# A third row-score bank, paid for with the bank of transpositions

## The chip, the cores and the metric

The kernel runs on one core of one Trainium2 chip. The metric is the device time of one launch in microseconds (us): 605.98 in the median of three runs before the change (604.44 to 607.40).

## The reference, cut to what matters

Eight sequences of 512 tokens with 128 channels go through two blocks. Both are modulated by a small conditioning vector. The first has a gated recurrence and a feed-forward part, the second causal attention with 16 heads of 8 channels and another feed-forward part. The change touches the attention:

```
sim = einsum('bhid,bhjd->bhij', q, k) / sqrt(hd)
sim = where(causal_mask, neg, sim)
sim_max = max(sim, axis=-1)
exp_sim = exp(sim - sim_max)
denom = sum(exp_sim, axis=-1) + exp(denom_bias)
out = (exp_sim / denom) @ v
```

The maximum of each query is needed before the exponential. The kernel therefore computes the scores twice: once with queries on the partitions, to take the maxima (row scores), and once transposed, with keys on the partitions, where the maxima are subtracted by extra rows of the product (column scores), so that the exponentials can be weighed with v directly.

## The kernel before, in words

The 16 heads of a sequence are taken in 4 groups of 4 heads. A group has 9 row units and 9 column units (k from 0 to 8); each fills one PSUM bank of 128 x 512 in f32. Over eight sequences there are 32 groups, called G = 0 to 31 here; g is the number inside the sequence, 0 to 3.

The order of the work is written out by hand. Time is cut into slots; a loop body has 40 slots (`PERIOD`), and a sequence goes through 200 of them, so up to five sequences are in work at once, each 40 slots behind the one before. Each engine's program is made by its own function `stage(b, q, T)`, which says what the engine does for sequence b at its slot T. In a slot the engine's program calls it for the youngest sequence first and the oldest last. Every engine takes its instructions strictly in that order and meets the others by semaphores.

- Row unit k of group g stands at T = 106 + 10 g + k (`T_ROW`). TensorE computes it (L780 to L791), VectorE takes the maxima from the bank (L1040 to L1055). There are two row banks; before it writes a unit, TensorE waits until VectorE has read the unit two places earlier (L783).
- After a group's ninth unit GpSimd splits the maxima into three bf16 parts, `max_parts` (L497), at T = 116 + 10 g (`T_MAX`). Its four small steps stand behind what else GpSimd has in that slot. In slot 36 of the loop body that is the normalisation of the youngest sequence (`T_RMS`, L538 to L550).
- Three slots later, at T = 119 + 10 g (`k == 3`), TensorE transposes the parts (L845 to L851) into the bank `turn`, ScalarE copies them to SBUF (L710 to L717), and SyncE issues four small loads that put them into the q stack (L421 to L433). In the loop body's slots this is 39 for g = 0, 9 for g = 1, 19 for g = 2, 29 for g = 3.
- Column unit k of a group stands at T = 126 + 10 g + k (`T_COL`), the exponentials on ScalarE behind it. There are two column banks.
- `weigh` (L808) multiplies the exponentials of two groups with v, in five bursts at T = 139, 141, ..., 147 (and 20 later), into `pv_bank`. ScalarE copies the bank at T = 148 (`o_copied`, L719 to L722), TensorE transposes the copy at T = 150 into `turn` (L855 to L862), VectorE divides by the denominators at T = 151 (`o_norm`, L1056 to L1072).
- In slot 38 TensorE also has the last product of the oldest sequence (`T_KV1`, L925, by the helper L738) and in slot 39 the transposition of the youngest but one (`T_HC1`, L888, by the helper L732), both called in the order of sequences described above.

All eight PSUM banks are in use: two row banks, two column banks, `pv_bank`, `front`, `end` and `turn`.

Of the kernel before, what the change touches and what calls it, by code (L numbers as in the profile page):

```python
# [5 lines left out]
ALU = mybir.AluOpType  # L6
# [5 lines left out]
NB = 8  # L12
# [108 lines left out]
def build(nc, x, w_in, w_norm, b_in, w_x, b_x, w_dt, b_dt, w_out, b_out, f0, c0T, wmod0,  # L121
# [3 lines left out]
    with ctx:  # L125
# [3 lines left out]
        def bank(name):  # L129
            return ctx.enter_context(nc.psum_tensor(name, [P, 512], F32))  # L130
# [93 lines left out]
        o_ch = sb("o_ch", [P, L])  # L224


        row_bank = [bank(f"row_bank{n}") for n in range(2)]
        col_bank = [bank(f"col_bank{n}") for n in range(2)]
        pv_bank = bank("pv_bank")
        front = bank("front")  # L230
        end = bank("end")
        turn = bank("turn")
        turn_b = turn[:, :].bitcast(BF16)


        names = """c_loaded w_loaded w_zero pool_zero pool_const vec_const vec_fill c_tanh_done c_silu_done
# [19 lines left out]
        def floor0(count):  # L256

            return max(count, 0) if isinstance(count, int) else count
# [13 lines left out]
        def tiles(t):  # L272
            return t.rearrange("p (t c) -> p t c", t=NT)
# [4 lines left out]
        def group_at(T, start):  # L278


            if 0 <= T - start < PERIOD:
                return (T - start) // SLOTS, (T - start) % SLOTS
            return None, None

        def half_at(T, start):

            if 0 <= T - start < PERIOD:
                return (T - start) // (2 * SLOTS), (T - start) % (2 * SLOTS)
            return None, None

        def blocks(t):
            return t.rearrange("p (n c) -> p n c", c=HP)
# [25 lines left out]
        def _(sp):  # L318
# [46 lines left out]
            def stage(b, q, T):  # L365
# [19 lines left out]
                for n, (store, stack) in enumerate(((T_STORE_Q, T_STACK_Q), (T_STORE_K, T_STACK_K))):  # L385
# [30 lines left out]
                    elif T == stack:  # L416
                        for half in range(2):
                            load(by_half(k_stack[HALF * half:HALF * (half + 1), q], half),
                                 k_dram[q].rearrange("j d (t s) l -> s (j d) t l", s=2)[half],
                                 "stacks_loaded")  # L420
                g, k = group_at(T, T_MAX)  # L421
                if k == 3:

                    G = NG * b + g
                    sp.wait_ge(s["max_loaded"], 16 * HG * G)
                    stand_alone(sp, G)
                    sp.wait_ge(s["max_copied"], G + 1)
                    stand_alone(sp, G)
                    for head in range(HG):
                        pair, half = head // 2, head % 2  # L430
                        n = PARTS * NQ * pair
                        load(q_stack[KA + PARTS * half:KA + PARTS * (half + 1), q, 2 * g + pair, :],
                             max_rows[n:n + PARTS * NQ, g % 2, HP * half:HP * (half + 1)], "max_loaded")  # L433
# [178 lines left out]
        def _(act):  # L612
# [35 lines left out]
            def stage(b, q, T):  # L648
# [58 lines left out]
                    second_part(0, b)  # L707
                if T == T_PART2_K:
                    second_part(1, b)
                g, k = group_at(T, T_MAX)  # L710
                if k == 3:

                    G = NG * b + g
                    act.wait_ge(s["max_loaded"], floor0(16 * HG * (G - 1)))
                    act.wait_ge(s["max_ps"], G + 1)
                    nc.scalar.activation(max_rows[:, g % 2], turn_b[0:2 * PARTS * NQ, 0:P],
                                         ACT.Copy).then_inc(s["max_copied"], 1)  # L717
# [10 lines left out]
        def _(pe):  # L728
            def turn4(src, dst, done):

                for t in range(NT):
                    mm = pe.transpose(dst[:, P * t:P * (t + 1)], src[:, t], ident[:, :])  # L732
                mm.then_inc(s[done], 1)
# [22 lines left out]
            for j, (n, k) in enumerate(((0, 4), (1, 1), (1, 4), (0, 3), (1, 0), (1, 3))):  # L756
# [5 lines left out]
            pe.transpose(end[0:2 * S, 0:D], w_in_sb[:, 0:2 * S], ident[:, :]).then_inc(s["w_turn_ps"], 1)  # L762
            pe.wait_ge(s["w_turn_done"], 1)
            pe.matmul(pv_bank[:, 0:2 * S], w_turned[:, :], w_xdt[:, :], start=True, stop=True)
            pe.matmul(turn[0:2 * S, 0:1], w_xdt[:, :], b_uzg[0:2 * S, :],
                      start=True, stop=True).then_inc(s["w_fold_ps"], 1)
            pe.wait_ge(s["vec_const"], 1)
            pe.wait_ge(s["mod_ready"], 1)
# [11 lines left out]
            def row_unit(b, q, g, k):  # L780

                G = NG * b + g
                pe.wait_ge(s["row_read"], floor0(NU * G + k - 1))  # L783
                dst = row_bank[(g + k) % 2]
                for n, (pair, i, c0) in enumerate(ROW_UNITS[k]):
                    for half in range(2):
                        t, size = 2 * g + pair, HP * (i + 1)
                        pe.matmul(dst[HP * half:HP * (half + 1), c0:c0 + size],  # L788
                                  q_stack[0:KA, q, t, HP * i:HP * (i + 1)], k_stack[0:KA, q, 2 * t + half, 0:size],
                                  start=(n == 0), stop=False, skip_group_check=True)  # L790
                mask(dst, [c0 // HP + i for _, i, c0 in ROW_UNITS[k]], mask_row, "row_ready")  # L791
# [16 lines left out]
            def weigh(b, q, h, burst):  # L808

                if burst == 0:  # L810
                    pe.wait_ge(s["o_copied"], 2 * b + h)
                pe.wait_ge(s["exp_done"], NU * (NG * b + 2 * h + 1) + min(2 * burst + 2, NU))
                for i in BURST_TILES[burst]:
                    for j in range(4):
                        unit, c0 = PROB_AT[j % 2, i]
                        mm = pe.matmul(pv_bank[32 * j:32 * (j + 1), HP * i:L], v_aug[:, q, i, 4 * h + j, :],  # L816
                                       probs[:, j // 2, unit, c0:c0 + L - HP * i], start=(i == 0),
                                       stop=(burst == NBURST - 1), skip_group_check=True)
                mm.then_inc(s["pv_step"], 1)
# [10 lines left out]
            def stage(b, q, T):  # L830
# [11 lines left out]
                g, k = group_at(T, T_COL)  # L842
                if k is not None and k < NU:
                    col_unit(b, q, g, k)
                g, k = group_at(T, T_MAX)  # L845
                if k == 3:
                    G = NG * b + g
                    pe.wait_ge(s["o_norm"], floor0(2 * b + g // 2 - 1))
                    pe.wait_ge(s["max_split"], G + 1)
                    stand_alone(pe, G)  # L850
                    pe.transpose(turn_b[:, 0:P], max_wide[:, :], identb[:, :]).then_inc(s["max_ps"], 1)  # L851
# [4 lines left out]
                if k == 2:  # L856

                    n = NG * b + 2 * h + 4
                    pe.wait_ge(s["max_copied"], min(n, NG * NB) if isinstance(n, int) else n)
                    pe.wait_ge(s["o_norm"], 2 * b + h)  # L860
                    pe.wait_ge(s["o_copied"], 2 * b + h + 1)
                    turn4(tiles(o_heads[:, :]), turn, "turn_ready")  # L862
                if T == T_HN:
                    pe.wait_ge(s["k_full"], b)
                    pe.wait_ge(s["hn_done"], b + 1)
# [68 lines left out]
        def _(dve):  # L934
# [54 lines left out]
            for n in range(2):  # L989
# [3 lines left out]
            nc.vector.tensor_copy(w_turned[:, :], end[0:2 * S, 0:D]).then_inc(s["w_turn_done"], 1)  # L993
            dve.wait_ge(s["w_fold_ps"], 1)
            nc.vector.tensor_copy(w_in_sb[:, 0:2 * S], pv_bank[:, 0:2 * S]).then_inc(s["w_scaled"], 1)
            nc.vector.tensor_scalar(b_xdt[0:S, :], turn[0:S, 0:1], b_xdt[0:S, :], None, ALU.add)\
                .then_inc(s["w_scaled"], 1)
            nc.vector.tensor_scalar(b_xdt[S:2 * S, :], turn[S:2 * S, 0:1], b_xdt[S:2 * S, :], 0.5, ALU.add,
                                    ALU.mult).then_inc(s["w_scaled"], 1)
            dve.wait_ge(s["w_scaled"], 8)  # L1000
            dve.wait_ge(s["vec_fill"], 10)
# [36 lines left out]
            def stage(b, q, T):  # L1038
                g, k = group_at(T, T_ROW)
                if k is not None and k < NU:  # L1040
# [2 lines left out]
                        dve.wait_ge(s["max_split"], floor0(G - 1))  # L1043
                    dve.wait_ge(s["row_ready"], NU * G + k + 1)
                    stand_alone(dve, G)
                    src, dst = row_bank[(g + k) % 2], row_max[:, g % 2]
                    if k < NU - 1:
                        for pair, i, c0 in ROW_UNITS[k]:
                            op = nc.vector.tensor_reduce(dst[:, pair, i:i + 1], src[:, c0:c0 + HP * (i + 1)],  # L1049
# [6 lines left out]
                if k == 3:  # L1056

                    n = 2 * b + h
                    dve.wait_ge(s["turn_ready"], n + 1)
                    heads = turn[:, :].rearrange("p (t h c) -> p t h c", t=NT, c=16)  # L1060
                    nc.vector.tensor_tensor(denom[:, :, :], heads[:, :, :, HD],
                                            over(exp_bias[:, 2 * HG * h:2 * HG * (h + 1)]), ALU.add)\
                        .then_inc(s["denom_step"], 1)
# [107 lines left out]
```

## Time and profile before

| | |
|---|---|
| median of three runs | 605.98 us (604.44 to 607.40) |
| the profiled execution | 604.39 us |
| its span in the profile | 602.6 us |
| TensorE matmul busy | 498.4 us (83%) |
| VectorE busy | 378.1 us (63%) |
| ScalarE busy | 292.0 us (48%) |
| GpSimd busy | 243.5 us (40%) |
| mean granted TensorE clock | 0.922 of full |

The profile records one execution. PE is TensorE, PEld its weight loads, DVE VectorE, ACT ScalarE, POOL GpSimd, SP SyncE. L788 is line 788 of the kernel, often the line of a helper. A tile's name stands for all its buffers. Idle time before an instruction is shown with what ended it; "issue" means that nothing which the profile shows was waited for. A chain of waits is followed back from the last instruction.

### The profile page before, as it was taken

The page shows a single profiled execution, that of the slowest core. Times are in us where ns is not written, and L with a number is a line of the kernel's source. Part 1 is how long each engine was busy: PE and PEld are TensorE (multiplying, and loading weights), DVE is VectorE, ACT ScalarE, POOL GpSimd, SP SyncE. Part 2 cuts the span into 40 slices and gives each one's busy share as a digit, 9 for nine tenths or more (in the row PEclk, how much of TensorE's full clock was granted, in tenths as well). Part 3 has the DMA queues.
Part 4 walks back from the last instruction along what each step waited for, and adds up shares of the span by engine and source line. Part 5 has one row for each costly group of instructions (what it writes and reads, how often), then busy time and mean ns, then how long its engine had stood idle before and what let it go on. Part 6 is the DMA issues. An engine that isn't in the chain of part 4 may idle for free.

```text
span 602.6 us, 15519 instructions
## 1 busy us (share of the span) xinstructions
PE 498.4 (83%) x5692; PEld 302.2 (50%) x5692; DVE 378.1 (63%) x1050; ACT 292.0 (48%) x523; POOL 243.5 (40%) x377
## 2 busy tenths in 40 slices
PE   6878539678888898889688989798989896899795
PEld 3657326254535454455345554555456453555464
DVE  6554452677746786688657775787487764867322
ACT  0012501164655465655475557555665583556631
POOL 4254641463445174527344544454344330310211
PEclk9899859678977799899898999899999997999999
DMA  4200170053005300540036002700170036010010
GB/s 124 71 18 0 46 146 15 9 134 65 24 19 134 59 25 11 118 101 25 3 89 138 25 2 70 156 25 2 49 153 11 3 82 127 4 26 3 2 24 17
DMA packets 40776, 32.48 MB, mean 54 GB/s; under 512 B 7157, under 2 KB 39414, under 8 KB 40702
## 3 DMA queue, kind: packets, MB, share of 16 engines
q1 hardware_dynamic: 40702, 31.49, 22.7%
q8 instruction: 47, 0.77, 0.5%
q14 instruction: 27, 0.22, 0.1%
HBM read 19.43 MB, written 11.56 MB: 51 GB/s over the span
## 4 chain that ended last, share of the span: by engine, by line
PE 48%; DVE 27%; issue 12%; POOL 6%; ACT 4%; SPq 1%; DMA 1%; DVEq 1%; POOLq 0%; ACTq 0%
PE row_bank L788 9%; PE pv_bank L816 8%; DVE row_max L1049 7%; PE col_bank L803 5%; DVE x_hat L1020 4%; DVE stats L1009 4%; PE front L738 4%; PE end L738 3%; PE front L732 2%; POOL rstd L474 2%; PE pv_bank L746 2%; PE end L904 2%; PE front L894 2%; PE front L898 2%; DVE mean_var L1015 2%
## 5 line engine op out<-in xcount | busy, mean ns | idle before, releaser
L1049 DVE TENSOR_REDUCE row_max<-row_bank 128x1 f32<-128x384 f32 (+3 forms) x448 | 183.7, 454 | 130.3 <-PE row_bank L776 129.8
L655 ACT ACTIVATE probs<-col_bank 128x512 f32<-128x512 f32 x288 | 167.4, 594 | 112.6 <-PE col_bank L776 108.9
L788 PE MATMUL row_bank<-k_stack,q_stack 96*64 96x512 bf16 (+7 forms) x1024 | 121.3, 309 | 39.1 <-DVE row_max L1049 32.8
L803 PE MATMUL col_bank<-q_stack,k_stack 102*64 102x512 bf16 (+7 forms) x1024 | 116.3, 298 | 8.7 <-DMA q_stack<-max_rows 5.5
L788 PEld LDWEIGHTS row_bank<-k_stack,q_stack 96*64 96x64 bf16 x1024 | 41.9, 112 | 117.6 <-DVE row_max L1049 70.5
L816 PE MATMUL pv_bank<-probs,v_aug 128*32 128x512 f32 (+7 forms) x1024 | 81.5, 426 | 0.0
L776 PE MATMUL row_bank<-mask_row,identb 128*64 128x128 bf16 (+1 forms) x576 | 64.9, 222 | 0.0
L776 PE MATMUL col_bank<-mask_col,identb 128*64 128x128 bf16 (+1 forms) x576 | 64.5, 220 | 0.0
L803 PEld LDWEIGHTS col_bank<-q_stack,k_stack 102*64 102x64 bf16 x1024 | 47.4, 115 | 21.8 <-ACT probs L655 7.3
L746 PE MATMUL pv_bank<-mask_row,identb 128*128 128x256 bf16 x376 | 48.3, 291 | 3.9 <-POOL max_wide L460 3.0
L746 PEld LDWEIGHTS pv_bank<-mask_row,identb 128*128 128x128 bf16 x376 | 39.2, 105 | 12.4 <-POOL max_wide L460 3.0
L816 PEld LDWEIGHTS pv_bank<-probs,v_aug 128*32 128x32 f32 x1024 | 25.3, 109 | 33.3 <-issue 25.7
L470 POOL TENSOR_SCALAR var_eps<-mean_var 128x4 f32<-128x4 f32 x32 | 9.3, 291 | 77.1 <-DVE mean_var L1015 77.1
L776 PEld LDWEIGHTS row_bank<-mask_row,identb 128*64 128x64 bf16 x576 | 34.2, 115 | 11.9 <-issue 2.7
L624 ACT ACTIVATE h_ch<-front,mod_col 128x512 f32<-128x512 f32 x16 | 12.5, 779 | 56.0 <-PE front L732 56.0
L481 POOL TENSOR_TENSOR x_hat<-h_ch 128x512 f32<-128x512 f32 x16 | 16.6, 1035 | 56.2 <-ACT h_ch L624 53.8
L1020 DVE TENSOR_SCALAR x_hat<-x,mean_var,rstd 128x128 f32<-128x128 f32 x96 | 32.7, 386 | 9.6 <-POOL rstd L474 9.6
L504 POOL CAST max_wide<-row_max 128x16 bf16<-128x16 f32 x32 | 11.8, 369 | 60.5 <-DVE row_max L1052 60.5
L474 POOL TENSOR_TENSOR rstd<-var_eps,neg_half 128x4 f32<-128x4 f32 x32 | 33.2, 1037 | 4.3 <-POOL var_eps L470 2.9
L776 PEld LDWEIGHTS col_bank<-mask_col,identb 128*64 128x64 bf16 x576 | 33.5, 113 | 0.0
L494 POOL TENSOR_TENSOR qk_part<-qk_full,qk_part 128x512 bf16<-128x512 f32 x16 | 19.4, 1211 | 32.6 <-ACT qk_part L646 32.6
L1052 DVE TENSOR_REDUCE row_max<-row_bank 128x2 f32<-128x512 f32 x32 | 21.9, 684 | 11.3 <-PE row_bank L776 11.2
(153 smaller groups left out, 746.2 us busy)
## 6 DMA issues: line engine op xcount, KB each, us to landing
k_stack<-k_parts SPq DMA_DIRECT2D x16, 384.0 KB
q_parts<-qk_part SPq DMA_DIRECT2D x8, 384.0 KB, 2.7
q_stack<-q_parts SPq DMA_DIRECT2D x16, 192.0 KB
k_parts<-qk_part SPq DMA_DIRECT2D x8, 384.0 KB, 3.7
mod<-mod_rows SPq DMA_DIRECT2D x8, 320.0 KB, 3.1
x_in<-in_L_attn_x SPq DMA_DIRECT2D x8, 256.0 KB, 2.9
q_stack<-q_parts SPq DMA_DIRECT2D x16, 128.0 KB
k_parts<-qk_part SPq DMA_DIRECT2D x8, 256.0 KB, 4.8
```

What stands on the lines that cost most here:

```text
L474: nc.gpsimd.tensor_tensor(rstd[n][:, :], var_eps[n][:, :], neg_half[:, :], ALU.pow).then_inc(s[f"ln{n}_rs"], 1)
L655: nc.scalar.activation(probs[:, g % 2, k], col_bank[(g + k) % 2][:, :], ACT.Exp)\
L738: mm = pe.matmul(dst[:, P * t:P * (t + 1)], lhs[:, P * t:P * (t + 1)], rhs, start=True, stop=True)
L746: pe.matmul(dst[:, P:3 * P], identb[:, :], mask_row[:, :, :].rearrange("p n c -> p (n c)").unsqueeze(1).broadcast_to([P, 2, P]), start=Tru ...
L776: mm = pe.matmul(out, identb[:, 0:HP], m[:, 0:len(places), :], start=False, stop=True, skip_group_check=True)
L788: pe.matmul(dst[HP * half:HP * (half + 1), c0:c0 + size], q_stack[0:KA, q, t, HP * i:HP * (i + 1)], k_stack[0:KA, q, 2 * t + half, 0:size] ...
L803: pe.matmul(dst[HP * half:HP * (half + 1), c0:c0 + size], k_stack[0:KB, q, 2 * t + half, HP * i:HP * (i + 1)], q_stack[0:KB, q, t, HP * i: ...
L816: mm = pe.matmul(pv_bank[32 * j:32 * (j + 1), HP * i:L], v_aug[:, q, i, 4 * h + j, :], probs[:, j // 2, unit, c0:c0 + L - HP * i], start=( ...
L1009: nc.vector.bn_stats(stats[n][:, t], src[:, t]).then_inc(s[f"ln{n}_stat"], 1)
L1020: nc.vector.tensor_scalar(x_hat[n][:, t], src[:, t], mean_var[n][:, t, 0:1], rstd[n][:, t:t + 1], ALU.subtract, ALU.mult).then_inc(s[f"ln{ ...
L1049: op = nc.vector.tensor_reduce(dst[:, pair, i:i + 1], src[:, c0:c0 + HP * (i + 1)], AX_X, ALU.max)
L1052: op = nc.vector.tensor_reduce(dst[:, :, 3], src[:, :].rearrange("p (n c) -> p n c", n=2), AX_X, ALU.max)
```

## The change

A third row bank is made, and the bank `turn` goes: both kinds of transposition are written into `pv_bank`. TensorE now waits for the row unit three places earlier. Since `pv_bank` accumulates from burst 0 to burst 4, the transpositions of maxima for even g move one slot earlier (slots 38 and 18), ahead of burst 0, while those of odd g stay in slots 9 and 29, behind ScalarE's copy of the bank, for which they now wait. Burst 0 waits for the previous `o_norm` and for the copy of the maxima transposed a slot before. The small product in the preparation that used `turn` uses the third row bank.

```
-        row_bank = [bank(f"row_bank{n}") for n in range(2)]
+        row_bank = [bank(f"row_bank{n}") for n in range(3)]
...
-        turn = bank("turn")
-        turn_b = turn[:, :].bitcast(BF16)
+        turn_b = pv_bank[:, :].bitcast(BF16)
...
+        def max_turn_at(T):
+
+            g, k = group_at(T, T_MAX)
+            return g if g is not None and k == 2 + g % 2 else None
...
(SyncE and ScalarE, at the loads and the copy of the maxima)
-                g, k = group_at(T, T_MAX)
-                if k == 3:
+                g = max_turn_at(T)
+                if g is not None:
...
(TensorE, row_unit)
-                pe.wait_ge(s["row_read"], floor0(NU * G + k - 1))
-                dst = row_bank[(g + k) % 2]
+                pe.wait_ge(s["row_read"], floor0(NU * G + k - 2))
+                dst = row_bank[k % 3]
...
(TensorE, weigh)
                 if burst == 0:
-                    pe.wait_ge(s["o_copied"], 2 * b + h)
+                    pe.wait_ge(s["o_norm"], 2 * b + h)
+                    n = NG * b + 2 * h + 3
+                    pe.wait_ge(s["max_copied"], min(n, NG * NB) if isinstance(n, int) else n)
...
(TensorE, stage)
-                g, k = group_at(T, T_MAX)
-                if k == 3:
+                g = max_turn_at(T)
+                if g is not None:
                     G = NG * b + g
-                    pe.wait_ge(s["o_norm"], floor0(2 * b + g // 2 - 1))
+                    if g % 2 == 0:
+                        pe.wait_ge(s["o_norm"], floor0(2 * b + g // 2 - 1))
+                    else:
+                        pe.wait_ge(s["o_copied"], 2 * b + g // 2)
                     pe.wait_ge(s["max_split"], G + 1)
...
                     pe.wait_ge(s["max_copied"], min(n, NG * NB) if isinstance(n, int) else n)
-                    pe.wait_ge(s["o_norm"], 2 * b + h)
                     pe.wait_ge(s["o_copied"], 2 * b + h + 1)
-                    turn4(tiles(o_heads[:, :]), turn, "turn_ready")
+                    turn4(tiles(o_heads[:, :]), pv_bank, "turn_ready")
...
(VectorE)
-                    src, dst = row_bank[(g + k) % 2], row_max[:, g % 2]
+                    src, dst = row_bank[k % 3], row_max[:, g % 2]
...
-                    heads = turn[:, :].rearrange("p (t h c) -> p t h c", t=NT, c=16)
+                    heads = pv_bank[:, :].rearrange("p (t h c) -> p t h c", t=NT, c=16)
```

## Rows read from the trace of the kernel before

**Rows 1.** Waits by cause, TensorE: waited for, us in total, times, longest us.
```profile
PE row_bank L788 <- DVE row_max L1049: 32.8, 33, 2.0
PE row_bank L788 <- DVE row_max L1052: 5.4, 12, 0.9
PE turn L851 <- POOL max_wide L514: 1.2, 1, 1.2
```

**Rows 2.** Timeline of TensorE, slots 38 and 39, group 20: start us, us, engine, line.
```profile
419.23 0.41 PE L788 MATMUL row_bank<-k_stack,q_stack 96*64 96x448 bf16 x4 [1.58 <-DVE row_max L1049]
...
419.53 0.39 PE L803 MATMUL col_bank<-q_stack,k_stack 102*64 102x64 bf16 x4
...
419.90 1.98 PE L738 MATMUL end<-wv_g,k_sq 128*128 128x128 f32 x8
...
423.34 0.27 PE L851 MATMUL turn<-identb,max_wide 128*128 128x128 bf16 x1
...
423.94 1.06 PE L816 MATMUL pv_bank<-probs,v_aug 128*32 128x512 f32 x8
```

**Rows 3.** Timeline of GpSimd, the same stretch.
```profile
419.48 1.10 POOL L549 TENSOR_TENSOR h_sq<-h_tok,h_rms 128x512 f32<-128x512 f32 x1 [0.18 <-POOL h_rms L545]
...
421.67 0.22 POOL L514 TENSOR_TENSOR max_wide<-max_rest,max_wide 128x16 bf16<-128x16 f32 x1 [0.18 <-POOL max_wide L511]
```

**Rows 4.** Timeline of both engines, slot 38, groups 8 and 4.
```profile
233.16 0.39 PE L803 MATMUL col_bank<-q_stack,k_stack 102*64 102x64 bf16 x4
235.30 0.22 POOL L514 TENSOR_TENSOR max_wide<-max_rest,max_wide 128x16 bf16<-128x16 f32 x1 [0.18 <-POOL max_wide L511]
...
167.65 0.64 PE L803 MATMUL col_bank<-q_stack,k_stack 102*64 102x64 bf16 x4
169.14 0.22 POOL L514 TENSOR_TENSOR max_wide<-max_rest,max_wide 128x16 bf16<-128x16 f32 x1
```

**Rows 5.** Timeline, slots 18 to 20, group 18: VectorE, GpSimd, TensorE.
```profile
390.08 2.79 DVE L1049 TENSOR_REDUCE row_max<-row_bank 128x1 f32<-128x512 f32 x6
390.21 0.22 POOL L514 TENSOR_TENSOR max_wide<-max_rest,max_wide 128x16 bf16<-128x16 f32 x1 [0.18 <-DVE mean_var L1015]
...
391.42 0.41 PE L788 MATMUL row_bank<-k_stack,q_stack 96*64 96x448 bf16 x4
...
394.55 0.59 DVE L1020 TENSOR_SCALAR x_hat<-x,mean_var,rstd 128x128 f32<-128x128 f32 x2
395.20 0.66 PE L732 MATMUL front<-ident,x_hat 128*128 128x128 f32 x4
```

**Rows 6.** Timeline, slot 9, group 17: TensorE, GpSimd, TensorE.
```profile
377.99 0.41 PE L788 MATMUL row_bank<-k_stack,q_stack 96*64 96x448 bf16 x4 [1.59 <-DVE row_max L1049]
...
378.77 0.22 POOL L514 TENSOR_TENSOR max_wide<-max_rest,max_wide 128x16 bf16<-128x16 f32 x1 [0.18 <-POOL max_wide L511]
...
379.09 0.26 PE L851 MATMUL turn<-identb,max_wide 128*128 128x128 bf16 x1 [0.36 <-issue]
```

**Rows 7.** Timeline of TensorE and ScalarE, odd groups 3 and 29.
```profile
157.21 0.23 PE L851 MATMUL turn<-identb,max_wide 128*128 128x128 bf16 x1
157.72 0.59 ACT L722 ACTIVATE o_heads<-pv_bank 128x512 f32<-128x512 f32 x1
...
542.35 0.23 PE L851 MATMUL turn<-identb,max_wide 128*128 128x128 bf16 x1
542.45 0.59 ACT L722 ACTIVATE o_heads<-pv_bank 128x512 f32<-128x512 f32 x1
```

**Rows 8.** Stretches: busy time (count) by engine, granted clock, DMA share, GB/s.
```profile
233.00:236.20 3.20, 3.11 (x41) 2.15 (x39) 2.10 (x6) 1.47 (x3) 1.88 (x5) 1.00 0.00 0
...
419.00:424.00 5.00, 4.77 (x41) 3.50 (x45) 2.38 (x7) 1.59 (x3) 2.18 (x6) 0.66 0.00 0
...
508.00:509.00 1.00, 1.00 (x10) 0.12 (x4) 0.00 (x0) 0.00 (x0) 0.00 (x0) 0.60 1.06 153
```

**Rows 9.** Timeline of TensorE, the longest wait of the loop.
```profile
503.11 0.64 PE L803 MATMUL col_bank<-q_stack,k_stack 102*64 102x512 bf16 x2 [4.56 <-DMA q_stack<-max_rows]
```

More of the change, by code:

```diff
@@ L764, in _ @@
             pe.matmul(pv_bank[:, 0:2 * S], w_turned[:, :], w_xdt[:, :], start=True, stop=True)
-            pe.matmul(turn[0:2 * S, 0:1], w_xdt[:, :], b_uzg[0:2 * S, :],
+            pe.matmul(row_bank[2][0:2 * S, 0:1], w_xdt[:, :], b_uzg[0:2 * S, :],
                       start=True, stop=True).then_inc(s["w_fold_ps"], 1)
@@ L844, in stage @@
                     col_unit(b, q, g, k)
-                g, k = group_at(T, T_MAX)
-                if k == 3:
+                g = max_turn_at(T)
+                if g is not None:
                     G = NG * b + g
-                    pe.wait_ge(s["o_norm"], floor0(2 * b + g // 2 - 1))
+                    if g % 2 == 0:
+                        pe.wait_ge(s["o_norm"], floor0(2 * b + g // 2 - 1))
+                    else:
+                        pe.wait_ge(s["o_copied"], 2 * b + g // 2)
                     pe.wait_ge(s["max_split"], G + 1)
@@ L995, in _ @@
             nc.vector.tensor_copy(w_in_sb[:, 0:2 * S], pv_bank[:, 0:2 * S]).then_inc(s["w_scaled"], 1)
-            nc.vector.tensor_scalar(b_xdt[0:S, :], turn[0:S, 0:1], b_xdt[0:S, :], None, ALU.add)\
+            nc.vector.tensor_scalar(b_xdt[0:S, :], row_bank[2][0:S, 0:1], b_xdt[0:S, :], None, ALU.add)\
                 .then_inc(s["w_scaled"], 1)
-            nc.vector.tensor_scalar(b_xdt[S:2 * S, :], turn[S:2 * S, 0:1], b_xdt[S:2 * S, :], 0.5, ALU.add,
+            nc.vector.tensor_scalar(b_xdt[S:2 * S, :], row_bank[2][S:2 * S, 0:1], b_xdt[S:2 * S, :], 0.5, ALU.add,
                                     ALU.mult).then_inc(s["w_scaled"], 1)
```

## The prediction

> **What bounds the kernel now.** I read the list of waits by cause first, then the timeline of TensorE beside those of VectorE and GpSimd wherever TensorE stood. TensorE is busy for 83% of the span and works nearly without a break in the attention loop, so a wait of TensorE there is time. The largest is exactly the one that the change aims at: row units wait for VectorE to have read an older unit, 32.8 + 5.4 = 38.2 us in 45 waits [rows 1]. The transposition of the maxima has so far waited for GpSimd only once, for 1.2 us [rows 1]. The reader is to see how that comes about: the transposition stands late enough in TensorE's order that GpSimd's four steps are over. In slot 38 of the loop body that is close. GpSimd has the normalisation of another sequence ahead of the steps (L549, from 419.48), and ends the last of them at 421.67 + 0.22 = 421.89 [rows 3]. TensorE comes to the transposition at 423.34, after a column unit, a long product (1.98) and a transposition of four tiles [rows 2].
>
> The row waits cluster at three places of each loop body: around slots 6 to 9 (A), 14 to 18 (B) and 36 to 38 (C). Each has its own cover behind it, so each is priced alone.
>
> **C, slot 38: even groups with g = 0.** The third bank lets TensorE do row unit k = 2 before VectorE has read k = 0, so the wait of 1.58 us at 419.23 goes [rows 2]. But the very next instruction is now the moved transposition: it belongs to the same sequence as the row unit, and the column unit (an older sequence) and the product L738 (the oldest) come behind it. It waits for GpSimd until 421.89, plus the 0.10 that passes between the two in the row of group 17 (378.77 + 0.22 to 379.09): 421.99 [rows 3, 6]. Before, the column unit stood at 419.53 [rows 2]. All that comes between it and burst 0 is the same in both kernels, the one transposition included, so burst 0 is late by 421.99 - 419.53 = 2.46 us if the clock is what it was. GpSimd's end does not follow TensorE's gain, since VectorE, which feeds it, is busy without a break in that stretch. For group 8 the same gives 235.30 + 0.22 + 0.10 - 233.16 = 2.46 [rows 4]; groups 12 and 16 lie in between, with the same differences. Four such groups: 9.8 us. Group 4 has no product L738 yet: 169.14 + 0.22 + 0.10 - 167.65 = 1.81 [rows 4]. Group 0, with no column units behind it either, I take at half of that, 0.9. Groups 24 and 28 have no normalisation ahead of them on GpSimd, and I take them at nothing. C costs 12.5 us. The bounds: nothing, if GpSimd is done in time, and even a gain of the 1.58 each, about 8 us; above, the clock, as a rival below. What waits behind the standing transposition is TensorE's whole queue, and behind that ScalarE's exponentials, which have nothing else to do meanwhile. SyncE's four loads of the maxima are issued some 1.4 us earlier than before; it passes no other transfer in that queue, and their column units start seven slots later, so it earns nothing.
>
> **B, slot 18: even groups with g = 2.** VectorE ends the reading of unit k = 0 at 390.08 + 0.67 (its share of the pair of 512-wide reads that open that row), 390.75; GpSimd ends at 390.43 [rows 5]. With three banks row unit k = 3 can start at 390.82 in place of 391.42, and the transposition is behind it already: 0.60 + 0.16 = 0.76 us earlier. This does not last. The transposition of x_hat at 395.20 needs VectorE's last x_hat, done at 394.55 + 0.59 = 395.14, and VectorE has been busy nearly without a break up to that [rows 5]: only its own wait of 0.5 us for the row unit before can be recovered. 0.5 in each of six groups (2, 6, 10, 14, 18, 22): a gain of 3.0 us, between 0 and 4.6 (six times 0.76).
>
> **A, slot 9: odd groups with g = 1.** The waits here (the last 1.59 at 377.99) are followed by the transposition at 379.09, which starts 0.10 us after GpSimd's end at 378.99 [rows 6]. It is not moved. The row unit comes earlier, the transposition does not; the wait changes its name from VectorE to GpSimd. I take 0.5 us of gain over all groups, from the two early ones where the margin is larger; between 0 and 2.
>
> **The new wait of odd groups for ScalarE.** A transposition may not touch `pv_bank` until ScalarE has copied it. In group 3 the copy ends at 157.72 + 0.59 = 158.31 and the transposition stood at 157.21: with 0.07 for the signal, 1.17 us [rows 7]. In group 29 it is 543.04 + 0.07 - 542.35 = 0.76 [rows 7]. Of the 16 odd groups seven are exposed so, with 3.8 us in all; one of them (group 25) lies ahead of TensorE's wait of 4.56 us for a transfer [rows 9], which swallows it. 3.0 us, between 0 (where ScalarE has caught up) and 3.8. Behind the standing instruction is TensorE's queue alone.
>
> **At nothing:** the wait of burst 0 for the copy of the maxima (ScalarE has a free slot for its 0.27 us) and for `o_norm`, eight slots old; the product in the preparation, the same two matmuls in another bank; the wait of the later transposition, which stood there before.
>
> **The sum.** 12.5 + 3.0 - 3.0 - 0.5 = 12.0 us slower. The profiled execution had 604.39 us, so 616.4 on its scale; the median of the runs shown is 1.6 above it: 618.0 us, a ratio of 1.020.
>
> **Rivals.** *The clock makes C dearer.* In C TensorE now stands for about 4 us at one place (1.58 + 2.46) where it stood for 1.58. After the 4.56 us wait that ended at 503.11 the granted clock was at the lower level (1.2 GHz) and came back only within 508.00 to 509.00, over 5 us after the engine had resumed [rows 8, 9]. In C of before it depends: group 8 had 1.00, group 20 0.66 over its stretch [rows 8]. From the column unit to burst 0 group 20 took 423.94 - 419.53 = 4.4 us at the mixed clock [rows 2]; group 8 took 3.0, all of it at 2.4 GHz. Wholly at the lower level it would be about 5.2 (3.0 times 1.98 over 1.16, the two lengths of the same product). That adds 2.2 in group 8 and 0.8 in three others: 4.6 us, 622.6 us. For it speaks the length of the wait, against it that part of the low stretch may fall into the wait itself. The Trainium skill, "TensorE: Matmul & The Clock Gate", section "HAM oscillation — how this bites in real kernels", says that a wait inside each pass of a loop can throttle the engine anew each time and that the price is paid in every pass. By that rule this rival is the likely one, at the same 622.6 us. Chance 20%.
>
> *Faster: the third bank's gain stands.* At C GpSimd would have to end its steps before TensorE has done row unit k = 2, 2.5 us earlier than in the rows. Then the moved transposition costs nothing and the row waits mostly go. The place is slot 38; above 2.5 us of slack it decides. All 38.2 us off the median would be 568; since A is bound by GpSimd and B by VectorE [rows 5, 6], I take half: 19 us, 587 us. For it speaks the size of [rows 1]; against it that GpSimd's steps wait for its own queue and not for TensorE [rows 3]. The Trainium skill, same page, section "A second HAM failure mode: psum-queue depth-cycling", says that short idles from cycling through PSUM banks make the clock swing. By it a third bank would also save low-clock time, some 1.4 us for each of three C stretches by the difference above; but the rows of group 8 show 1.00 behind a wait of that very kind, so I add nothing. Chance 12%.
>
> *The waits only change names.* The delay at C is given back because the engines behind it were late anyway, as at A. 606 us, between 603 and 609. Against it: behind C the timelines show VectorE and GpSimd idle for TensorE again and again, so they would only wait longer. Chance 13%.
>
> **How the numbers follow.** My forecast has 55% and by itself covers 612 to 622: C between 9 and 13, the wait for ScalarE 0 to 3.8, B 0 to 4.6. The range goes down to the edge of the no-change case and up past the clock rival, 606 to 626; what it leaves out is most of the faster case and some of the no-change one. A measurement of this kernel can tell a difference of about 0.5%, 3 us, from none. Slower by more than that: forecast and clock, 75%; within it 13%; faster 12%.
>
> **What would show it.** In the profile after, TensorE's waits for row_max fall from 38.2 to below 15 us, and a wait of the transposition for max_wide of GpSimd rises from 1.2 to some 20 us, about 4 us in each of groups 8, 12, 16 and 20. A wait for o_heads stands before transpositions of odd groups. If instead the transposition in slot 38 shows no wait, or VectorE's idle does not grow behind it, the forecast is wrong; if the granted clock behind it is 0.50 for 5 us, the first rival holds.

## The result, and the profile after

The changed kernel takes 613.95 us in the median of four runs (612.01 to 616.96); the kernel before 605.21 us in the median of four (600.29 to 607.40; the 605.98 above are three of these). The ratio is 1.016, 95% interval 1.0082 to 1.0238: 8.7 us slower. The forecast was 618.0 us, in a range of 606 to 626. The profiled execution of the changed kernel is its slowest, 616.96 us, with a span of 615.2 us, 12.6 more than the 602.6 of before; the traces below therefore show some 4 us more of difference than the medians.

In the changed kernel the transposition of maxima is line L860, row units are L792, column units L807, GpSimd's last step of the maxima L518, ScalarE's copy of the weighted values L726. TensorE's waits by cause (us in total, times, longest us):

```profile
PE pv_bank L860 <- POOL max_wide L518: 22.5, 10, 3.6
PE pv_bank L860 <- issue: 21.9, 8, 4.6
...
PE pv_bank L860 <- ACT o_heads L726: 3.8, 7, 1.1
...
PE row_bank L792 <- DVE row_max L1057: 3.2, 7, 0.8
...
PE row_bank L792 <- DVE row_max L1060: 2.3, 4, 0.7
```

The row waits of 38.2 us [rows 1] have shrunk to 5.5. In their place the transposition now stands 22.5 + 21.9 us. The entry "issue" names no releaser; the timeline shows that it is the same wait. This is slot 38, group 20, all engines (start us, us, engine, line):

```profile
425.83 0.39 PE L792 MATMUL row_bank<-k_stack,q_stack 96*64 96x448 bf16 x4
...
427.34 0.68 DVE L1057 TENSOR_REDUCE row_max<-row_bank 128x1 f32<-128x512 f32 x1
...
428.33 1.10 POOL L553 TENSOR_TENSOR h_sq<-h_tok,h_rms 128x512 f32<-128x512 f32 x1 [0.18 <-POOL h_rms L549]
...
430.52 0.22 POOL L518 TENSOR_TENSOR max_wide<-max_rest,max_wide 128x16 bf16<-128x16 f32 x1 [0.18 <-POOL max_wide L515]
430.84 0.26 PE L860 MATMUL pv_bank<-identb,max_wide 128*128 128x128 bf16 x1 [4.56 <-issue]
431.03 0.64 PE L807 MATMUL col_bank<-q_stack,k_stack 102*64 102x64 bf16 x4
...
431.71 2.08 PE L742 MATMUL end<-wv_g,k_sq 128*128 128x128 f32 x8
433.58 1.06 PE L736 MATMUL front<-ident,x_hat 128*128 128x128 f32 x4
...
435.47 0.76 DVE L1057 TENSOR_REDUCE row_max<-row_bank 128x1 f32<-128x448 f32 x2 [5.68 <-PE row_bank L780]
...
435.78 1.25 PE L822 MATMUL pv_bank<-probs,v_aug 128*32 128x512 f32 x8
```

The third bank does what it is for: row unit k = 2 runs at 425.83, before VectorE has even begun to read k = 0 (427.34). What follows at once is the moved transposition, and it stands 4.56 us until GpSimd has ended its last step, 430.74. It starts 0.10 later, the delay that was read from [rows 6]. The column unit, the long product, the transposition of tiles and burst 0 stand behind it. Before, the same row unit waited 1.58 us, but the first three of those pieces then started while GpSimd worked, and TensorE came to the transposition only after GpSimd was done [rows 2, 3]. The 4.56 us appears four times to the hundredth (groups 8, 12, 16, 20), 3.6 in groups 0 and 4, 1.35 in group 24.

The clock follows the wait. In the same stretch (its length, busy time and count of PE, PEld, DVE, ACT and POOL, the granted clock, DMA share and GB/s):

```profile
425.00:431.00 6.00, 1.44 (x23) 0.80 (x19) 4.32 (x13) 2.11 (x4) 4.32 (x9) 0.86 0.00 0
431.00:437.00 6.00, 6.00 (x40) 3.59 (x39) 1.35 (x3) 2.25 (x4) 0.00 (x0) 0.57 0.03 5
```

After the wait TensorE is busy without a break and runs mostly at the lower of its two levels, 1.2 GHz: the granted clock is 0.50 in each microsecond from 431 to 436, and the long product takes 2.08 us. In group 20 this is only in part new: before, it took 1.98 us there, at a mixed clock of 0.66 [rows 2, 8]. In group 8 the clock was full before and the same product took 1.16 us; now it takes 2.08.

At slot 9 the wait has only changed its name:

```profile
383.57 0.41 PE L807 MATMUL col_bank<-q_stack,k_stack 102*64 102x512 bf16 x2 [0.26 <-ACT probs L659]
388.32 0.22 PE L860 MATMUL pv_bank<-identb,max_wide 128*128 128x128 bf16 x1 [2.51 <-POOL max_wide L518]
...
399.79 0.22 PE L860 MATMUL pv_bank<-identb,max_wide 128*128 128x128 bf16 x1 [0.92 <-issue]
```

Before there were waits of 0.30 (not among the rows shown), 1.59 and 0.36 there [rows 6]; now there is one of 2.51. The last row is slot 18 of group 18, where VectorE's row waits gave way to 0.92 us for GpSimd.

The lengths between successive bursts 0 put the loss in place. The stretches that end in slot 39, and so contain slot 38, grew in the four full loop bodies from 31.4, 31.9, 31.4 and 31.7 us to 34.4, 34.7, 35.0 and 35.0; those that end in slot 19 went from 33.6, 30.1, 32.5 and 30.2 to 30.3, 30.1, 32.6 and 29.5. The first four grew by 12.7 us together, the second four shrank by 3.8, of which 3.3 is the first one alone.

### The profile page after: what moved, and what is told of

Its sections match the earlier page's. It is cut to its first block, busy times and chain, and to the rows that moved or that the text cites. A ratio compares the mean times of both kernels' runs of the same rounds, so it can differ in the third digit from the quotient of the medians.

```text
span 615.2 us, 15531 instructions
## 1 busy us (share of the span) xinstructions
PE 496.5 (81%) x5692; PEld 304.2 (49%) x5692; DVE 376.6 (61%) x1050; ACT 292.2 (48%) x523; POOL 243.5 (40%) x377
## 4 chain that ended last, share of the span: by engine, by line
PE 45%; DVE 20%; issue 15%; POOL 8%; ACT 6%; SPq 3%; DMA 2%; POOLq 0%; DVEq 0%; ACTq 0%
PE pv_bank L822 8%; PE row_bank L792 7%; DVE row_max L1057 6%; PE col_bank L807 5%; PE end L742 4%; PE front L742 3%; DVE x_hat L1028 3%; PE front L736 3%; SPq L324 3%; DVE stats L1017 2%; PE pv_bank L750 2%; PE front L902 2%; DVE ffn_out L1035 2%; POOL rstd L478 2%; PE front L906 2%
## 5 line engine op out<-in xcount | busy, mean ns | idle before, releaser
L807 PE MATMUL col_bank<-q_stack,k_stack 102*64 102x512 bf16 (+7 forms) x1024 | 116.5, 299 | 10.5 <-DMA q_stack<-max_rows 5.3
L792 PE MATMUL row_bank<-k_stack,q_stack 96*64 96x512 bf16 (+7 forms) x1024 | 120.1, 307 | 5.8 <-DVE row_max L1057 3.2
L792 PEld LDWEIGHTS row_bank<-k_stack,q_stack 96*64 96x64 bf16 x1024 | 42.3, 113 | 75.7 <-DVE row_max L1057 32.3
L807 PEld LDWEIGHTS col_bank<-q_stack,k_stack 102*64 102x64 bf16 x1024 | 46.8, 115 | 25.1 <-ACT probs L659 10.5
L750 PE MATMUL pv_bank<-mask_row,identb 128*128 128x256 bf16 x376 | 46.9, 286 | 3.7 <-POOL max_wide L464 3.0
L860 PE MATMUL pv_bank<-identb,max_wide 128*128 128x128 bf16 x32 | 7.5, 234 | 48.2 <-POOL max_wide L518 22.5
L1028 DVE TENSOR_SCALAR x_hat<-x,mean_var,rstd 128x128 f32<-128x128 f32 x96 | 32.6, 385 | 9.6 <-POOL rstd L478 9.6
L628 ACT ACTIVATE h_ch<-front,mod_col 128x512 f32<-128x512 f32 x16 | 12.5, 779 | 47.5 <-PE front L736 47.5
L780 PEld LDWEIGHTS col_bank<-mask_col,identb 128*64 128x64 bf16 x576 | 33.6, 113 | 0.0
```

The lines of the kernel that those rows point to most:

```text
L750: pe.matmul(dst[:, P:3 * P], identb[:, :], mask_row[:, :, :].rearrange("p n c -> p (n c)").unsqueeze(1).broadcast_to([P, 2, P]), start=Tru ...
L780: mm = pe.matmul(out, identb[:, 0:HP], m[:, 0:len(places), :], start=False, stop=True, skip_group_check=True)
L792: pe.matmul(dst[HP * half:HP * (half + 1), c0:c0 + size], q_stack[0:KA, q, t, HP * i:HP * (i + 1)], k_stack[0:KA, q, 2 * t + half, 0:size] ...
L807: pe.matmul(dst[HP * half:HP * (half + 1), c0:c0 + size], k_stack[0:KB, q, 2 * t + half, HP * i:HP * (i + 1)], q_stack[0:KB, q, t, HP * i: ...
L1028: nc.vector.tensor_scalar(x_hat[n][:, t], src[:, t], mean_var[n][:, t, 0:1], rstd[n][:, t:t + 1], ALU.subtract, ALU.mult).then_inc(s[f"ln{ ...
```

## The experiments

The theory: the loss is the place of the g = 0 transposition, ahead of older work and behind GpSimd's queue. The rivals: the shared bank's waits, the clock, and a third bank that earns nothing. Every kernel was timed in five rounds beside the kernel before, whose median was 604.7 to 605.8 us in all three series. The first series (e1 to e4) ran on one chip, the other two on another, so differences between series are best read from the ratios.

**The move alone (e1).**

```
(kernel before, at the loads, the copy and the transposition of maxima)
+        def max_turn_at(T):
+
+            g, k = group_at(T, T_MAX)
+            return g if g is not None and k == 2 + g % 2 else None
...
-                g, k = group_at(T, T_MAX)
-                if k == 3:
+                g = max_turn_at(T)
+                if g is not None:
```

> The kernel before with one edit: the transposition of the maxima of even groups stands one slot earlier (still in its own bank, two row banks, no new wait). Theory (the moved transposition meets GpSimd in slot 38): it stands about 2.1 us for GpSimd behind a row wait of 1.58 us in groups 8, 12, 16 and 20, burst 0 comes 2.46 us late there, 1.8 and 0.9 in groups 4 and 0; in all 12.5 us slower than before, about 617.5 us. Rival (the loss of the change comes from the shared bank and its waits, not from the place): no change, 605 us, within 3.

Measured: 620.79 us, ratio 1.0272 (1.0232 to 1.0312), 15.9 us slower. The profile shows the wait where it was expected, behind the old row wait:

```profile
365.56 0.41 PE L793 MATMUL row_bank<-k_stack,q_stack 96*64 96x448 bf16 x4 [1.58 <-DVE row_max L1054]
368.32 0.27 PE L856 MATMUL turn<-identb,max_wide 128*128 128x128 bf16 x1 [2.29 <-POOL max_wide L519]
```

With its own bank and without any new wait the move costs more than the whole change. The place is the cause, and the rival of the shared bank does not explain it. The price was 12.5 by the schedule; 3.4 more was measured.

**The third bank alone (e2).**

```
(changed kernel)
-        row_bank = [bank(f"row_bank{n}") for n in range(3)]
+        row_bank = [bank(f"row_bank{n}") for n in range(2)]
...
+        spare = bank("spare")
...
-                pe.wait_ge(s["row_read"], floor0(NU * G + k - 2))
-                dst = row_bank[k % 3]
+                pe.wait_ge(s["row_read"], floor0(NU * G + k - 1))
+                dst = row_bank[(g + k) % 2]
```

> The changed kernel with two row banks in place of three, all else kept (shared bank, moved transpositions, new waits); the freed bank is used only in the preparation. It prices the third bank by itself. Theory: without it the row waits of slots 36 to 38 come back, but they lie ahead of the wait for GpSimd, which shrinks by as much; the same at slot 9; only slot 18 is worse. 3 to 5 us slower than the changed kernel, 617 to 619 us. Rival (the third bank does earn its 38 us of row waits, and the other edits cost more than that): 640 us or more. Rival (the third bank earns nothing at all): 614 us.

Measured: 631.06 us, ratio 1.0422 (1.0381 to 1.0464). Beside the other edits, the third bank is worth 17.1 us (against 613.95, in another series; 16 by the ratios), not 3 to 5: a miss. The waits say little of it. At slot 38 two waits, with a row unit of 0.75 us between them, stand for the one of 4.56 us, 1.58 + 0.75 + 2.01 = 4.34 us in all:

```profile
437.21 0.64 PE L793 MATMUL row_bank<-k_stack,q_stack 96*64 96x448 bf16 x4 [1.58 <-DVE row_max L1058]
439.97 0.26 PE L861 MATMUL pv_bank<-identb,max_wide 128*128 128x128 bf16 x1 [2.01 <-issue]
```

In the last two full loop bodies this kernel is no slower there than the changed one (34.60 and 34.61 against 35.03 and 35.02 us between the bursts 0 that end in slot 39, groups 16 and 20). The spans of the two profiled executions differ by 12.4 us. Some 4 of them lie in the four stretches that end in slot 19, 6 in the slot 39 stretches of groups 4, 8 and 12, and 4 behind the last full body, while groups 16 and 20 give back 0.8 (and the time up to the first burst 0 another 0.4). One place of the difference is slot 18. First this kernel, then the changed one, the same place, group 6 (TensorE):

```profile
202.68 0.41 PE L793 MATMUL row_bank<-k_stack,q_stack 96*64 96x512 bf16 x2 [0.39 <-DVE row_max L1058]
...
203.88 0.41 PE L793 MATMUL row_bank<-k_stack,q_stack 96*64 96x512 bf16 x2 [0.51 <-DVE row_max L1061]
...
205.82 0.64 PE L793 MATMUL row_bank<-k_stack,q_stack 96*64 96x448 bf16 x4 [1.26 <-DVE row_max L1058]
...
208.46 1.94 PE L823 MATMUL pv_bank<-probs,v_aug 128*32 128x512 f32 x8
```

```profile
203.45 0.22 PE L860 MATMUL pv_bank<-identb,max_wide 128*128 128x128 bf16 x1 [0.92 <-issue]
...
204.40 1.06 PE L822 MATMUL pv_bank<-probs,v_aug 128*32 128x512 f32 x8
```

Behind the three short waits (0.39, 0.51, 1.26) the products of burst 0 take 1.94 us, behind the single one of 0.92 they take 1.06. The clock has fallen in one and not in the other. The waits alone do not decide this, though. In e2 they are the same at slot 18 of groups 6, 10, 14 and 18 (within 0.01 us, with the same work between them). Behind them the clock fell in groups 6 and 10, and stayed up in 14 and 18. This is group 14, and then the stretch behind the longest wait in group 6 and in group 14:

```profile
343.40 0.41 PE L793 MATMUL row_bank<-k_stack,q_stack 96*64 96x448 bf16 x4 [1.27 <-DVE row_max L1058]
...
345.04 1.06 PE L823 MATMUL pv_bank<-probs,v_aug 128*32 128x512 f32 x8
```

```profile
205.00:212.00 7.00, 6.18 (x48) 2.61 (x48) 4.17 (x13) 1.91 (x5) 1.53 (x4) 0.51 0.27 51
...
343.00:347.00 4.00, 3.54 (x47) 1.75 (x48) 3.31 (x9) 1.52 (x4) 1.28 (x3) 1.00 0.10 21
```

What tells the two cases apart stays open. The rows gave a new theory: a large part of the third bank's worth, and of the move's price, is the clock. Counted over the stretches of 1 us between 100 and 600, the time at the lower level is 68 us in the kernel before, 82 in the changed one, 96 in e1, 99 in e2 and 45 in e3, which follows below (worked out from the granted clock of each stretch: twice what is missing to 1.00).

**Filled waits (e10, e11), which test that theory.** The freed bank of e2 takes matmuls whose result nobody reads, ahead of the row units where TensorE stands longest, and in e11 also ahead of the transposition of g = 0. They are extra work.

```
(e2)
+FILL_ROWS = ((1, 2), (2, 3), (3, 2))
...
+                    if (g, k) in FILL_ROWS and not (isinstance(b, int) and b > 5):
+                        busy(12, spare)
                     row_unit(b, q, g, k)
...
(e11 besides, ahead of the transposition)
+                    if g == 0 and not (isinstance(b, int) and b > 5):
+                        busy(18, spare)
```

> The kernel with two row banks (e2, 631.1 us), and 12 idle-time matmuls of 128 x 256 into the freed bank ahead of each row unit at which TensorE stands longest for row_max (sequences 0 to 5). They lengthen the work by nothing where the wait covers them, 1.3 us each at full clock. Theory (the third bank's 17 us come in good part from the clock, which falls behind the row waits): the clock stays up in most of slots 6 to 20, 620 to 625 us. Rival (the third bank's gain is the waiting time itself): 631 us or a few more.

> As the last, with 18 more such matmuls ahead of the moved transposition of each group g = 0, where TensorE stands for GpSimd. Theory: slots 38 and 39 then keep the clock of 2.4 GHz too; what is left of the loss there is the wait alone, 2.46 us per group; 5 to 8 us less than the last kernel, 613 to 619 us. Rival (the clock has no part in the price of slot 38): as the last kernel.

Measured: e10 610.32 us, ratio 1.0060 (1.0034 to 1.0085), 20.7 us less than e2 (another series, whose kernel before was 0.9 slower) and 10 below the forecast of 620 to 625; e11 606.63 us, ratio 0.9997 (0.9972 to 1.0023), 3.7 less again, where 5 to 8 were forecast. Time at the lower level fell from 99 us to 34 and 20. The stretch from 100 to 500 us, first e2, then e10, then e11:

```profile
100.00:500.00 400.00, 331.88 (x3834) 189.26 (x3831) 269.98 (x762) 211.91 (x381) 173.13 (x267) 0.89 0.24 55
```

```profile
100.00:500.00 400.00, 353.56 (x4282) 207.48 (x4278) 278.16 (x781) 222.68 (x401) 180.37 (x276) 0.97 0.25 57
```

```profile
100.00:500.00 400.00, 361.87 (x4416) 215.34 (x4416) 279.52 (x786) 224.40 (x405) 180.44 (x276) 0.98 0.26 58
```

TensorE does more and the kernel is faster: not the idle time at the row banks but the slower clock after it made most of e2's loss. Place by place: the wait of 2.29 us at slot 38 stands in e10 in groups 8, 12, 16 and 20. The clock stayed up behind it in the first two and fell in the last two, and the stretches up to burst 0 are 32.9, 32.9, 35.0 and 35.0 us. In e11, where that wait is filled, the clock stays up and all four are 32.8 or 32.9. This holds for e2; how the third bank's 17.1 us divide between waiting and clock in the changed kernel itself was not measured, since that has no free bank for such matmuls. The same idle patterns as in e2 stand in the kernel before, so it may gain from filling too; that was not tried.

**The wait of odd groups for ScalarE (e4).**

```
(kernel before)
+                    if g % 2:
+                        pe.wait_ge(s["o_copied"], 2 * b + g // 2)
                     pe.wait_ge(s["max_split"], G + 1)
```

> The kernel before with only the wait of odd groups' transpositions for ScalarE's copy of the weighted values added. Theory: 3.0 us slower than before, 608 us, with waits for o_heads of 3.8 us in all over seven groups. Rival (ScalarE has caught up, the wait moves and costs nothing): 605 us; with five rounds a difference of 3 us should just show.

Measured: 608.88 us, ratio 1.0074 (1.0045 to 1.0103), 4.0 us slower. The interval is 2.7 to 6.2 us, and the expected 3.0 lies in it. The changed kernel shows 3.8 us in seven waits, as counted beforehand from the rows, and the trace of e4 shows 4.0 us in front of the same seven transpositions.

**The transposition back in slot 39 (e3).**

```
(changed kernel)
-            return g if g is not None and k == 2 + g % 2 else None
+            return g if g is not None and k == (3, 3, 2, 3)[g] else None
```

> The changed kernel with the transposition of group g = 0 put back into slot 39 (k == 3), that of g = 2 left in slot 18. Theory: the work of slot 38 and 39 stands ahead of it again, so the 4.56 us waits shrink to about 1 us (GpSimd's end at 421.99 against TensorE at some 420.9 on the scale of before) and burst 0 comes about 1.4 us earlier than before, the waits of odd groups for ScalarE (3 us) stay, and slot 18 gains 3: 7 us less than before, 598 us, 16 less than the changed kernel. Rival (burst 0 then waits for ScalarE's copy of the maxima, just transposed, 0.7 us or more in each of eight groups, and the clock falls all the same): 605 to 609 us.

Measured: 596.44 us, ratio 0.9862 (0.9832 to 0.9891): 17.5 us less than the changed kernel, and faster than the kernel before. The wait is 1.13 us where it was 4.56:

```profile
413.02 0.22 PE L860 MATMUL pv_bank<-identb,max_wide 128*128 128x128 bf16 x1 [1.13 <-issue]
```

A wait of burst 0 for the copy, the rival, does not appear among TensorE's waits. One slot of one transposition is the whole loss of the change and more. The clock has a part in this, which was not priced by itself: 45 us at the lower level against 82.

**GpSimd's order (e5, e6).** If the transposition stays in slot 38, its releaser can come sooner.

```
(changed kernel; e5 has the first edit, e6 both)
-T_RMS = 36
+T_RMS = 37
-T_PART3_K = 86
+T_PART3_K = 87
```

> The changed kernel with the youngest sequence's normalisation on GpSimd one slot later (T_RMS 37 for 36), so that the four steps of the maxima of groups g = 0 come ahead of it; the transposition stays in slot 38. Theory (the change is dear because these steps stand behind other work of GpSimd): they end some 2.5 us earlier, the wait of 4.56 us falls to about 2, burst 0 comes where it came before or earlier; 10 to 14 us less than the changed kernel, 600 to 604 us. Rival (the steps wait for VectorE's reading of the ninth row unit, not for GpSimd's own queue): the wait stays, 614 us.

> As the last, and GpSimd's last part of k one slot later too (T_PART3_K 87 for 86), so that in slot 6 the maxima of groups g = 1 come ahead of it. Theory: the waits of 2.4 to 2.5 us for GpSimd at slot 9 go as well, in groups 1, 5, 9, 13, 17, 21; 1 to 2 us each: 8 us less than the last kernel, 592 to 596 us, with at most 5 us of waits for max_wide left. Rival (VectorE's chain of the scan or SyncE's transfers bind at slot 9): 600 us or more, and a wait of column units for a transfer or of row units for row_max takes the place.

Measured: e5 595.65 us, ratio 0.9854 (0.9811 to 0.9898), 18.3 less than the changed kernel and 4 below what was expected; e6 592.29 us, ratio 0.9796 (0.9735 to 0.9856). In e5 GpSimd ends the maxima of group 20 ahead of the normalisation, and the wait is 1.93:

```profile
409.67 0.22 POOL L518 TENSOR_TENSOR max_wide<-max_rest,max_wide 128x16 bf16<-128x16 f32 x1 [0.18 <-POOL max_wide L515]
411.48 1.04 POOL L553 TENSOR_TENSOR h_sq<-h_tok,h_rms 128x512 f32<-128x512 f32 x1 [0.18 <-POOL h_rms L549]
```

So the steps waited for GpSimd's own queue, not for VectorE. In e6 a transfer has become a large wait of TensorE: column units wait for the loads of the maxima, 18.9 us where e5 had 6.7.

```profile
PE col_bank L807 <- DMA q_stack<-max_rows: 18.9, 7, 5.0
```

The waits for GpSimd ahead of the transposition fell from 28.6 us in e5 to 11.9 (not to 5, as expected), so most of what they gave back went to this transfer and, by 3.2 us, to ScalarE's copy. This fits the 3.4 us that the second edit earned in place of 8; e9 below takes the transfer's wait away.

**Both remedies (e7), and GpSimd's order without the banks (e8).** e7 is e6 with the line of e3; e8 is the kernel before with the two edits of e6.

> The two edits of GpSimd's order together with the g = 0 transposition put back into slot 39. Theory: all waits for max_wide are gone; against the changed kernel with that transposition put back (596.4 us measured) it gains 1.1 us at slot 39 and 1 to 2 at slot 9 per loop body: 586 to 590 us, below both kernels. Rival (the engines behind are bound otherwise): 594 to 597 us.

> The kernel before with only the two edits of GpSimd's order. It tells whether the gain is GpSimd's order alone or needs the third bank. Theory: with two row banks TensorE stands for row_max (38 us) ahead of each transposition, so GpSimd's earlier end helps little: 602 to 605 us. Rival (the order is all that counts and the third bank adds nothing to it): as fast as the last kernel, 590 us or less.

Measured: e7 587.07 us, ratio 0.9724 (0.9679 to 0.9769), within its forecast; e8 597.55 us, ratio 0.9899 (0.9845 to 0.9953). GpSimd's order alone earns 7 us, more than the 0 to 3 expected; the bank and the kept slot earn another 10 on top. Each adds to the other.

**SyncE's order (e9).**

```
(e7)
-T_STACK_Q = 87
-T_STORE_K = 88
-T_STACK_K = 92
+T_STACK_Q = 90
+T_STORE_K = 91
+T_STACK_K = 94
```

> The fastest kernel so far (e7, 587.1 us: third bank, g = 0 transposition in slot 39, both edits of GpSimd's order), with SyncE's large transfers of the q stack and of k behind the small loads of the maxima (T_STACK_Q 90, T_STORE_K 91, T_STACK_K 94 for 87, 88, 92). Column units there wait 18.6 us in all for those loads. Theory: the loads stand in SyncE's queue behind ten large issues; moved ahead of them, the waits fall below 5 us: 575 to 580 us. Rival (the large transfers then come too late for the next sequence's row units, or the engines behind are bound otherwise): 585 us or more, with row units that wait for k_stack or q_stack.

Measured: 581.95 us, ratio 0.9601 (0.9577 to 0.9624). Faster than e7 by 5.1 us (7 by the ratios, as this is another series), but 2 above the forecast, as its rival had it in part:

```profile
PE row_bank L792 <- DMA k_stack<-k_parts: 8.1, 5, 4.8
```

The wait for the maxima's loads has gone and a smaller one for the next sequence's k stack has come. This is the fastest version, 4.0% below the kernel before.

## Why the prediction was right, and where not

The direction, the place and the median within its range were right: 618.0 forecast, 613.95 measured. By its steps:

- **C, slot 38 (12.5 us).** The mechanism is shown by e1, e3 and e5: TensorE comes early, stands for GpSimd's last step, and older work stands behind it. The release came 0.10 us after the step, as read from the rows. The size by itself was too small: e1 measured 15.9 us. Most of what was missing is the clock. In group 8, which ran at full clock before, the way from the transposition to burst 0 took 238.79 - 234.49 = 4.3 us in place of 3.0:

```profile
234.49 0.22 PE L860 MATMUL pv_bank<-identb,max_wide 128*128 128x128 bf16 x1 [4.56 <-issue]
...
238.79 1.07 PE L822 MATMUL pv_bank<-probs,v_aug 128*32 128x512 f32 x8
```

  In groups 12, 16 and 20 the same way is longer than before by 0.2, 0.6 and 0.5 us, so the clock adds 2.6 us there in all (2.5 in e1). The other 0.9 of e1's 3.4 was not taken apart. Group 24, taken at nothing, waited 1.35 us.
- **The wait for ScalarE (3.0 us).** 3.8 us in seven places, and 4.0 us of time in e4.
- **A, slot 9 (a gain of 0.5).** The wait changed its name, 2.51 for the waits before. e6 shows that GpSimd's queue was the reason: there waits of 0.55 to 0.71 us for ScalarE's copy are left in the groups that waited some 2.5.
- **B, slot 18 (a gain of 3.0).** This is the mis-sized term. The third bank by itself is worth 17.1 us (e2), where the sum had 3.5 for A and B together. The waiting time was rightly judged, mostly not recovered; the sum had no term for the clock that can fall behind a chain of short waits, which e10 prices at 20.7 us in e2. Against the kernel before, the stretches that end in slot 39 and slot 19 tell something else: those of slot 19, which hold A and B, shrank by 3.8 us, and the sum had 3.5. But the gain is not 0.5 in each group. 3.3 of it are in group 6 alone, where the time at the lower level fell from 13 to 6 us. That the size fits there is luck.
- Taken by way of e2, the sum has two errors of opposite signs. Move and shared bank without the third bank cost 26.2 us where the sum had 15.5; the third bank gave back 17.1 where it had 3.5. So 10.7 too little on one side and 13.6 too little on the other nearly cancel, and that the total came so near the forecast is in good part luck. The clock stands on both sides. Of the 26.2, e1 and e4 explain 15.9 + 4.0; the rest of 6 was not taken apart.
- **The clock rival** had the right mechanism and too high a price: 2.6 us over the four groups where it said 4.6. Its sign, a granted clock of 0.50 for 5 us behind the wait, did come, in group 20 from 431 to 436. All of the work there ran at the lower level and took 4.75 us from column unit to burst 0 (435.78 - 431.03), where the rival said 5.2 and before were 4.4. In group 8 the lower level began only behind the wait (granted clock 0.91 from 234 to 235, then 0.50) and ended before burst 0, so only part of the work paid, 1.3 us in place of 2.2. The Trainium skill, "TensorE: Matmul & The Clock Gate", section "HAM oscillation — how this bites in real kernels", says that a wait in every pass of a loop can throttle the engine anew in every pass. The trace agrees: the clock was at the lower level behind each of the four waits of 4.56 us, and filling the waits for GpSimd in e11 gave 3.7 us. The section "A second HAM failure mode: psum-queue depth-cycling" of the same page of the Trainium skill, by which short idles between groups of matmuls make the clock swing, was given no price in the prediction on the strength of one stretch, group 8 (1.00), though group 20 in the same rows shows 0.66. e10 agrees with the rule. The slot 18 rows of e2 show it at work in groups 6 and 10, 1.94 us for products that take 1.06, and not in groups 14 and 18, with the same waits.
- **The faster rival** asked for GpSimd to be done 2.5 us earlier. In e5 GpSimd's end came some 2.6 us earlier against TensorE's arrival (a wait of 1.93 in place of 4.56), so part of the wait was left, and the kernel was already faster than before.
- The signs named ahead: row waits below 15 us (5.5), waits of the transposition of some 20 us in all and about 4 us each in four groups (4.56 each, and 26.8 over all groups with g = 0; over all slots they are 44.4, since the waits at slots 9 and 18 took GpSimd's name too).

## What to carry to other kernels

An instruction that is moved earlier in a strictly ordered queue takes its wait with it: compare the end of its releaser with the end of what stands right ahead of it in the new place, and count all that is queued behind, other sequences' work too. A further buffer saves waiting only if the next instruction in the same queue does not then stand for something that ends as late; if that is another engine's queue, mend the order there first (here two constants, worth 7 us even without the bank). And a wait or a chain of short waits on TensorE can cost more than its length, as the clock may fall behind it. So an estimate from idle time alone can be too low both for what a new wait costs and for what a removed one gives back.

## What the runs showed of the hardware

Extra matmuls made a kernel faster: 12 matmuls whose result nobody reads, ahead of each of the row units with the longest waits, took e2 from 631.06 to 610.32 us, while the granted clock of 100 to 500 us rose from 0.89 to 0.97. Waits of 0.39, 0.51 and 1.26 us, with some 0.7 us of work between them, were followed by the lower clock in groups 6 and 10 of e2, and in groups 14 and 18 the same waits were not (granted clock 0.51 behind them in group 6, 1.00 in group 14). In the same way the wait of 2.29 us in e10 was followed by the lower clock in groups 16 and 20 and not in 8 and 12. A single wait of 0.92 us, at slot 18 of the changed kernel, was followed by it in none of groups 6, 10, 14 and 18.
